# Context products of a second layer on half the rows of TensorE, with the turned probabilities in their scores' bank

## The diff under test

The turned probabilities are written back to the bank of their scores and copied by one ScalarE instruction to a dense tile. Each context product is made by two matmuls instead of one: 64 keys of one sequence (rows 0 to 63 or 64 to 127 of TensorE) against its 64 queries, with the first sequence's result in one bank and the second's in the next, which are the former banks PT and C. The tokens of a bank are interleaved (query, tile), so one ScalarE or VectorE instruction still takes one head from both banks, and the output products read their weights with a stride of two elements. The block-diagonal tiles and their zeros on GpSimd go. The next score product in a bank waits for the copy of the turned probabilities instead of the probabilities.

```diff
@@ -293,7 +293,7 @@
         kT_late = sb("kT_late", [P, KV_SLOTS - KV_EARLY, 2, B, KEYS])
         kT = [kT_early[:, n, :, :, :] for n in range(KV_EARLY)] + [kT_late[:, n, :, :, :] for n in range(KV_SLOTS - KV_EARLY)]
         v += [sb(f"v_{n}", [P, NT, 2 * HD1]) for n in range(KV_EARLY, KV_SLOTS)]
-        blocks = [sb(f"blocks_{n}", [P, 2, NT, P]) for n in range(2)]
+        turned_probs = [sb(f"turned_probs_{n}", [P, T]) for n in range(2)]
 
         with ExitStack() as mlps:
             gT = [sb(f"gT_{h}", [P, NF, T], F32R, scope=mlps) for h in ("hi", "lo")]
@@ -303,7 +303,8 @@
 
         fill_bank = [bank(f"fill_{n}") for n in range(FILL_BANKS)]
         S = [bank(f"S_{n}") for n in range(2)]
-        PT, C, acc = bank("PT"), bank("C"), bank("acc")
+        PT_C = ctx.enter_context(nc.psum_tensor("PT_C", [P, 2, BANK], F32))
+        PT, C, acc = PT_C[:, 0, :], PT_C[:, 1, :], bank("acc")
 
 
         x_loaded, small_loaded, late_small_loaded = sem("x_loaded"), sem("small_loaded"), sem("late_small_loaded")
@@ -315,7 +316,7 @@
         unit_loaded = [sem(f"unit_{n}_loaded") for n in range(STAGES)]
         set_up = signal("set_up", ["warm", "power", "eps"] + [st for st in STEPS["DVE"] if st in (("set_up",), ("V0", SELF))])
         set_up_by_pool = signal("set_up_by_pool", named("POOL", "bv", "mask", "bias_keys"))
-        zeros = signal("zeros", ["v0", "early keys", "late keys", "blocks"])
+        zeros = signal("zeros", ["v0", "early keys", "late keys"])
         unit_hi = signal("unit_hi", [st[1:] for st in named("ACT", "hi")])
         unit_lo = {by_dve: signal("unit_lo_by_dve" if by_dve else "unit_lo_by_pool", [st[1:] for st in named("DVE" if by_dve else "POOL", "lo")])
                    for by_dve in (True, False)}
@@ -409,6 +410,22 @@
 
             return tile[:, :, t * P:(t + 1) * P].rearrange("p e (b q) -> p b e q", q=SEQ)
 
+        def context(b, odd, t):
+
+            return PT_C[:, b, odd * P:(odd + 1) * P].rearrange("p (q t) -> p t q", t=NT)[:, t, :]
+
+        def of_head(odd):
+
+            return PT_C[:, :, odd * P:(odd + 1) * P]
+
+        def by_row_half(tile, odd):
+
+            return tile[:, odd, :].rearrange("p (b n) -> p b n", b=2)
+
+        def tokens_of(tile, odd, t):
+
+            return tile[:, odd, :].rearrange("p (n t) -> p t n", t=NT)[:, t, :]
+
         def by_head(ap):
 
             return ap[:, 0:T].rearrange("p (b e q) -> p b e q", e=2, q=SEQ)
@@ -517,9 +534,6 @@
 
                     pool.wait_ge(x_added.sem, x_added.after((1, NT - 1)))
                     pool.memset(kT_late[:, :, :, :, SEQ], 0.0).then_inc(zeros.sem, 1)
-                    for n in range(2):
-                        last = pool.memset(blocks[n][:, :, :, :], 0.0)
-                    last.then_inc(zeros.sem, 1)
 
             pool.memset(v0[:, :, :, :], 0.0).then_inc(zeros.sem, 1)
             pool.memset(kT_early[:, :, :, :, SEQ], 0.0).then_inc(zeros.sem, 1)
@@ -600,18 +614,12 @@
                 elif kind == "T":
                     g = key[0]
                     act.wait_ge(T_full.sem, T_full.after(st))
-                    if g == 0:
-                        act.wait_ge(zeros.sem, zeros.after("blocks"))
-                    pt = PT[:, 0:T].rearrange("p (t e q) -> p t e q", e=2, q=SEQ)
-                    for b in range(2):
-                        part = slice(b * SEQ, (b + 1) * SEQ)
-                        last = act.activation(blocks[g % 2][part, :, :, part].rearrange("p e t q -> p t e q"), pt[part, :, :, :], ACT.Copy)
-                    last.then_inc(T_taken.sem, 1)
+                    act.activation(turned_probs[g % 2][:, :], s_bank(("S", g))[:, 0:T], ACT.Copy).then_inc(T_taken.sem, 1)
                 elif kind == "PV":
                     g = key[0]
                     act.wait_ge(C_full.sem, C_full.after(st))
                     for odd in range(2):
-                        act.activation(ctxT[g % CTX_SLOTS][0][:, odd, :], C[:, odd * T:(odd + 1) * T], ACT.Identity,
+                        act.activation(by_row_half(ctxT[g % CTX_SLOTS][0], odd), of_head(odd), ACT.Identity,
                                        bias=col("xv1", 2 * g + odd)).then_inc(ctx_hi.sem, 1)
                 elif kind == "up":
                     m, f = key
@@ -790,8 +798,8 @@
                     g = key[0]
                     for odd in range(2):
                         dve.wait_ge(ctx_hi.sem, ctx_hi.after(st + (1,)))
-                        dve.scalar_tensor_tensor(ctxT[g % CTX_SLOTS][1][:, odd, :], C[:, odd * T:(odd + 1) * T], col("xv1", 2 * g + odd),
-                                                 ctxT[g % CTX_SLOTS][0][:, odd, :].bitcast(F32), ALU.add, ALU.subtract).then_inc(ctx_lo.sem, 1)
+                        dve.scalar_tensor_tensor(by_row_half(ctxT[g % CTX_SLOTS][1], odd), of_head(odd), col("xv1", 2 * g + odd),
+                                                 by_row_half(ctxT[g % CTX_SLOTS][0], odd).bitcast(F32), ALU.add, ALU.subtract).then_inc(ctx_lo.sem, 1)
                 elif kind == "up":
                     m, f = key
                     for i in range(2):
@@ -1012,7 +1020,7 @@
                     pe.wait_ge(act_took.sem, act_took.after(("Q", g)))
                     before = SCORES[SCORES.index(st) - 2]
                     if before[0] == "S":
-                        pe.wait_ge(probs_done.sem, probs_done.after(("N", before[1])))
+                        pe.wait_ge(T_taken.sem, T_taken.after(("T", before[1])))
                     else:
                         pe.wait_ge(raised0.sem, raised0.after(("E0",) + before[1:]))
                     if g == 0:
@@ -1026,11 +1034,9 @@
                 elif kind == "T":
                     g = key[0]
                     pe.wait_ge(probs_done.sem, probs_done.after(("N", g)))
-                    if g >= 1:
-                        pe.wait_ge(T_taken.sem, T_taken.after(("T", g - 1)))
                     for t in range(NT):
                         first = t * P
-                        last = pe.transpose(PT[:, first:first + P], probs[g % 2][:, t * P:(t + 1) * P], const("ident"))
+                        last = pe.transpose(s_bank(("S", g))[:, first:first + P], probs[g % 2][:, t * P:(t + 1) * P], const("ident"))
                     last.then_inc(T_full.sem, 1)
                 elif kind == "PV":
                     g = key[0]
@@ -1040,9 +1046,11 @@
                         pe.wait_ge(ctx_lo.sem, ctx_lo.after(("PV", g - 1, 1)))
                     for odd in range(2):
                         for t in range(NT):
-                            first = odd * T + t * P
-                            last = pe.matmul(C[:, first:first + P], v[g % KV_SLOTS][:, t, odd * HD1:(odd + 1) * HD1], blocks[g % 2][:, odd, t, :],
-                                             start=True, stop=True)
+                            for b in range(2):
+
+                                keys = slice(b * SEQ, (b + 1) * SEQ)
+                                last = pe.matmul(context(b, odd, t), v[g % KV_SLOTS][keys, t, odd * HD1:(odd + 1) * HD1],
+                                                 turned_probs[g % 2][keys, t * P + odd * SEQ:t * P + (odd + 1) * SEQ], start=True, stop=True)
                     last.then_inc(C_full.sem, 1)
                 elif kind == "out":
 
@@ -1054,7 +1062,7 @@
                     if st == FIRST_APART:
                         consumed(LAST_IN_THIRD)
                     w = unit(("qo", g))
-                    three_halves(pe, acc_half(a, t), lambda h, odd: ctxT[g % CTX_SLOTS][h][:, odd, t * P:(t + 1) * P],
+                    three_halves(pe, acc_half(a, t), lambda h, odd: tokens_of(ctxT[g % CTX_SLOTS][h], odd, t),
                                  lambda h, odd: w[h][:, UNIT // 2 + odd * D:UNIT // 2 + (odd + 1) * D], range(2),
                                  first=first_in_bank(st), last=st in ENDS, late=0,
                                  ready=lambda h, odd: ((ctx_hi, ctx_lo)[h].sem, (ctx_hi, ctx_lo)[h].after(("PV", g, odd))))\
```

## The program it belongs to

```python
def _cross_attention(q_in, kv_in, wq, bq, wk, bk, wv, bv, wo, bo, bias_k, bias_v):
    b, q_len, _ = q_in.shape
    t = kv_in.shape[1]
    qh = (q_in @ wq + bq).reshape(b, q_len, H, K)
    kh = (kv_in @ wk + bk).reshape(b, t, H, K)
    vh = (kv_in @ wv + bv).reshape(b, t, H, K)
    kh = jnp.concatenate([kh, jnp.broadcast_to(bias_k, (b, 1, H, K))], axis=1)
    vh = jnp.concatenate([vh, jnp.broadcast_to(bias_v, (b, 1, H, K))], axis=1)
    scale = jnp.sqrt(jnp.asarray(K, q_in.dtype))
    logits = jnp.einsum('bqhk,bthk->bhqt', qh, kh) / scale
    weights = jax.nn.softmax(logits, axis=-1)
    ctx = jnp.einsum('bhqt,bthk->bqhk', weights, vh).reshape(b, q_len, H * K)
    return ctx @ wo + bo
...
res = x
h = _layer_norm(x, ln1_scale, ln1_offset)
x = res + _cross_attention(h, xf_1, wq1, ...)
res = x
h = _layer_norm(x, ln2_scale, ln2_offset)
x = res + _cross_attention(h, xf_2, wq2, ...)
h = _layer_norm(x, ln_mlp_scale, ln_mlp_offset)
h = gelu(h @ w_fc1 + b_fc1) @ w_fc2 + b_fc2
return x + h
```

## Baseline

| what | us |
| --- | --- |
| time, median of 3 (lowest to highest) | 211.91 (211.19 to 212.36) |
| the profiled execution's own time | 211.76 |
| its span in the profile | 209.6 |
| PE busy, whole span | 197.3 (94%) |
| PEld busy | 186.9 (89%) |
| DVE / ACT / POOL busy | 140.0 / 133.6 / 105.2 |
| PE busy, 160 to 180 us (second attention) | 20.00 of 20.00 |
| PE busy, 180 to 195 us | 13.45 of 15.00 |

### Its profile

One profiled execution on the slowest core, in us unless ns is written; L12 is line 12 of the kernel. 1 busy time (PEld: TensorE's weight loads), 2 busy tenths in 40 slices (PEclk: granted clock), 3 DMA queues, 4 the chain that ended last, 5 costly groups with the idle time before them and its releaser, 6 DMA issues.

```text
span 209.6 us, 4364 instructions; the slowest of 8 cores (207.1 to 209.6 us)
## 1 busy us (share of the span) xinstructions
PE 197.3 (94%) x1702; PEld 186.9 (89%) x1702; DVE 140.0 (67%) x317; ACT 133.6 (64%) x263; POOL 105.2 (50%) x65
## 2 busy tenths in 40 slices
PE   7499997999989999999999999999999999989894
PEld 7497897989889989999999999998999999979894
DVE  2339996987895988874855547449574656637781
ACT  2324674485878279547787987778467896761830
POOL 3134775388444946469026480397903449005820
PEclk9769999999999999999999999999999999999999
DMA  5988996711377253876400504963632220200001
GB/s 97 295 199 174 220 322 160 224 38 50 133 267 254 60 195 148 298 154 168 139 0 3 200 5 163 277 210 117 188 103 106 99 100 3 100 0 3 0 5 50
DMA packets 9813, 27.91 MB, mean 133 GB/s; under 512 B 1184, under 2 KB 2496, under 8 KB 9792
## 3 DMA queue, kind: packets, MB, share of 16 engines
q1 hardware_dynamic: 9792, 27.62, 44.3%
HBM read 27.09 MB, written 0.52 MB: 132 GB/s over the span
## 4 chain that ended last, share of the span: by engine, by line
PE 80%; DVE 9%; ACT 3%; DMA 3%; POOL 2%; issue 1%; SPq 1%; DVEq 0%
PE fill L242 44%; PE acc L242 13%; PE C L1044 7%; PE S L1023 4%; DMA small_sb<-in_small 3%; PE PT L911 3%; PE S L952 2%; PE PT L1033 2%; PE C L974 1%; PE PT L962 1%; POOL ring_lo L492 1%; DVE S L732 1%; DVE S L734 1%; DVE peak L740 1%; DVE v L769 1%
## 5 line engine op out<-in xcount | busy, mean ns | idle before, releaser
L492 POOL TENSOR_TENSOR ring_lo<-stage,ring_hi 128x1024 fp32r<-128x1024 f32 (+1 forms) x38 | 91.7, 2426 | 66.7 <-ACT ring_hi L543 66.6
L543 ACT ACTIVATE ring_hi<-stage 128x1024 fp32r<-128x1024 f32 (+1 forms) x44 | 45.0, 1039 | 10.0 <-DMA stage<-in_w_units 9.2
L242 PE MATMUL fill<-hT_hi,ring_hi 128*128 128x256 f32 x108 | 32.5, 305 | 0.6 <-DVE hT_lo L686 0.6
L242 PE MATMUL fill<-hT_hi,ring_lo 128*128 128x256 f32 x108 | 30.6, 287 | 0.0
L242 PE MATMUL fill<-hT_lo,ring_hi 128*128 128x256 f32 x108 | 28.8, 285 | 0.0
L793 DVE SCALAR_TENSOR_TENSOR ctxT_lo<-C,small_sb,ctxT_hi 128x256 fp32r<-128x256 f32 x32 | 14.0, 478 | 17.7 <-ACT ctxT_hi L614 17.7
L242 PEld LDWEIGHTS fill<-hT_hi,ring_hi 128*128 128x128 f32 x108 | 21.1, 196 | 1.5 <-DVE hT_lo L686 0.9
L242 PEld LDWEIGHTS fill<-hT_hi,ring_lo 128*128 128x128 f32 x108 | 21.2, 196 | 0.0
L242 PEld LDWEIGHTS fill<-hT_lo,ring_hi 128*128 128x128 f32 x108 | 20.2, 195 | 0.0
L499 POOL TENSOR_TENSOR rstd<-mv,power 128x1 f32<-128x1 f32 x12 | 6.6, 556 | 25.6 <-DVE mv L646 25.3
L242 PE MATMUL fill<-c_hi,ring_hi 128*128 128x256 f32 x64 | 18.7, 293 | 0.6 <-DVE v L769 0.6
(11 more groups left out here) (130 smaller groups left out, 506.4 us busy)
## 6 DMA issues: line engine op xcount, KB each, us to landing
stage<-in_w_units SPq DMA_DIRECT2D x43, 512.0 KB, 4.7
bv_rel<-bv_scratch SPq DMA_DIRECT2D x8, 256.0 KB, 6.6
stage<-in_w_units SPq DMA_DIRECT2D x2, 256.0 KB, 6.2
rows_sb<-in_rows SPq DMA_DIRECT2D x1, 512.0 KB, 6.0
rows_sb<-in_rows SPq DMA_DIRECT2D x1, 384.0 KB, 9.3
x_sb<-in_x SPq DMA_DIRECT2D x1, 256.0 KB, 3.0
c_raw<-in_cT SPq DMA_DIRECT2D x1, 256.0 KB, 8.5
bv_scratch<-bv_raw SPq DMA_DIRECT2D x1, 256.0 KB, 4.5
```

What stands on the lines that cost most here:

```text
L242: done = pe.matmul(out, weights(a, part), moving(b, part), start=(first and n == 0), stop=(last and n == len(products) - 1))
L492: pool.tensor_tensor(lo, whole, hi.bitcast(F32), ALU.subtract).then_inc(unit_lo[False].sem, 1)
L543: act.activation(hi, whole, ACT.Copy).then_inc(unit_hi.sem, 1)
```

## Measured

Slower: a run takes 2.8% more time than it did.

| | before | after |
| --- | --- | --- |
| time, median of 4 runs each on one chip, us | 211.55 (210.98 to 212.36) | 217.83 (216.79 to 218.22) |
| span by core, us | 207.1 to 209.6 | 212.3 to 215.5 |
| PE busy on the profiled core, us | 197.3, 1702 passes | 202.5, 1830 passes |
| ACT busy, us | 133.6 | 127.1 |

The kernel became slower by 6.28 us: ratio 1.028, 95% interval 1.0246 to 1.0314.

The account below looks back on a forecast made before the run. The prediction took TensorE to bound the kernel where the change acts, with nearly all of a context product's cost on the path. It summed 211.9 + 1.7 (slots with switching) - 0.6 (ScalarE's copy) = 213.0 us, range 208.2 to 217.5.

Parts of the forecast that it names:

- I count half of the switching as hidden: Context products: entering and leaving halves costs 0.27 us; with half hidden, 3.8 us more over sixteen becomes 1.7 us.
- The passes: Context products: sixteen 128-column loads, halves loading together, need 0.86 us; the slot before was about 0.89 us.
- the way to 208.4 us: Context products: half-row loads take half the time, a product fits in 0.71 us; 2.9 us go, 0.6 at the waits.
- The strided weights: Output products: weights read at every second element, which no row prices; a risk above the forecast, given no size.
- ScalarE's single copy: ScalarE: two 0.377 us copies become one, gaining only where TensorE waits for copy or context: about 0.6 us in all.

## Afterwards

### Why the prediction was wrong

The forecast was 213.0 us, range 208.2 to 217.5, from 211.9; measured were 217.83 against 211.55 us. The direction was right. The forecast change of 1.1 us was about a sixth of the measured one, and the range ended 0.3 us too low.

**The main cause.** Changing TensorE from all rows to half the rows and back costs about 0.34 us, and it does so on TensorE's critical path at nearly all of the sixteen context products. A single small matmul added ahead of each context product made the kernel 4.98 us slower on half the rows than the same matmul on all rows (223.14 against 218.16 us). With the context products put back on all rows, into one bank, while the new place of the turned probabilities and the strided weights stayed, the loss was gone (ratio to the kernel before 1.0016, interval 0.9967 to 1.0065). In the trace, the first weight load behind a change of rows starts together with its own matmul, 0.20 to 0.21 us after the start of the last pass; without a change of rows it starts with the pass before and is hidden. The Trainium skill, page "TensorEngine Tiling (Array Packing)", section Key Properties, has the rule: a change of the tiling mode drains TensorE. The trace agrees in that no load runs ahead across such a change; the ends of its passes are modelled, so it doesn't show that the array is empty.

**The step that failed: "I count half of the switching as hidden".** The prediction read 0.27 us of switching from the score products, which already run in halves of the columns, and counted 0.135 of it, without a row that showed hiding. At twelve of the sixteen products none of it is hidden: from the last pass ahead of a product to the second pass of the output product after it, the kernel went from 1.131 to 1.480 us, 0.349 us more, of which 0.01 is the stride and under 0.01 the pace of the passes. TensorE had no idle time for it to vanish in: it was busy 20.00 of the 20 us from 160 to 180 us, before and after. The price was read a little low too, as the reading stopped at the first pass behind the score product, and the second one comes later as well (223 ns after the first). By the same four steps a score product shows about 0.33 us. So the term for the switching was 16 x 0.135 = 2.2 us; with the 0.34 us counted whole it is 5.4 us, and the trace, whose sixteen products lose 4.65 us in all, lies near that.

**Where less was lost.** Two context products stand ahead of a score product, which has to change to halves anyway. The way into the score product is 205 ns from whole rows and 202 ns from row halves, so these two lose only the way in: 0.15 us, and 0.04 us where TensorE had waited 0.11 us before. The one ahead of a transpose loses 0.30 us.

**The passes: right in substance.** The prediction said that sixteen passes on half the rows would save nothing to speak of, since each still loads 128 weight columns and two halves load together, 8 x 0.107 = 0.86 us where the product had taken 0.89. They take 8 x 0.112 = 0.90 us. Doubling the moving columns left the time (ratio 1.0293 against 1.028 of the change); halving the weight columns took it to 0.9956, the product's first to last pass from 837 to 463 ns. The Trainium skill, page "TensorE: Matmul & The Clock Gate", section LDWEIGHTS, says that a load's time goes by its columns and not by its rows; the trace agrees, with 187 ns for 128 columns on 64 rows, 191 ns for 128 on 128 rows and about 134 ns for 64 on 64 rows. That a load of half the rows might take half the time, the way to 208.4 us, is thereby out.

**The strided weights: named, not priced.** The output products read every second element as weights, and passes that follow one another stand about 122 ns apart instead of 117. With adjacent weights the pace was again 117 ns, and the stretch from the first context product to the last pass was 0.55 us shorter.

**ScalarE's single copy: mis-sized.** The prediction took 0.6 us off. ScalarE did get 6.5 us less work (133.6 to 127.1 us busy), but TensorE waits for that copy only at the very last product of the second attention, where transpose to product went from 1.27 to 1.07 us: 0.2 us, the change of rows included.

**The sum.** From the first context product to the last pass, TensorE took 4.84 us longer. That is the sixteen products, 4.65 us with the gain at the last copy in it, and about 0.3 us for the stride in the other output passes, less 0.1 us that lie ahead of the first product. The other 1.4 of the 6.28 us lie outside this stretch, and their cause is open. In the profiled executions the first product started 0.67 us later in the middle of the cores, with ranges that overlap (103.1 to 105.5 us before, 102.9 to 106.1 after). On four of the eight cores the program ended about 1.1 us later after the last pass (4.07 to 4.27 us, against 2.93 to 3.11 on the other four and on all cores before), which none of the kernels changed for the experiments showed.

### What to carry to other kernels

Before a matmul is split over parts of the array, count two things. The first is which of load and stream sets its pace: here the load, which the split doubled in number and did not shorten. The second is how often the order of work changes between whole and split: each visit costs about a third of a microsecond unless several splits share one visit, and on a full TensorE all of it is paid. A piece of the same kernel that already changes mode gives the price; take it whole, up to the second pass behind it. Here a split product directly ahead of a score product paid only its way in; no run put all sixteen there.

### What the runs showed of the hardware

- Two halves of the rows do run together: their loads start about 7 ns apart in the trace, and the pairs 112 ns apart.
- A visit to half rows costs the same for one matmul (0.336 us) as for eight (0.33 to 0.34 us).
- From row halves TensorE goes to column halves in 202 ns, hardly other than from whole rows (205 ns).
- A weight load that reads every second float32r element takes 198 ns where an adjacent one takes 190, and a stream of such loads goes about 122 ns instead of 117 ns a pass.
- With 64 weight columns the way out is shorter: 148 ns to the first output pass, as behind the score products, where it is 202 ns with 128.
